# Thirty chunks of a delta-rule attention layer: six chunks in the loop body instead of one

**Profile.** One profiled execution on the slowest core, in us unless ns is written; L12 is line 12 of the kernel. 1 busy time (PEld: TensorE's weight loads), 2 busy tenths in 40 slices (PEclk: granted clock), 3 DMA queues, 4 the chain that ended last, 5 costly groups with the idle time before them and its releaser, 6 DMA issues.

```text
span 3549.2 us, 86916 instructions
## 1 busy us (share of the span) xinstructions
PE 3291.3 (93%) x23968; PEld 2920.5 (82%) x24096; DVE 2714.1 (76%) x8720; ACT 2423.9 (68%) x5922; POOL 2145.0 (60%) x5380
## 2 busy tenths in 40 slices
PE   4999999999999999999999999999999999999986
PEld 4888888888888888888888888888888888888875
DVE  4777777877777777778787777777778777778773
ACT  3777667767767766777776777676677676677662
POOL 3766666666656656666666666666666666566660
PEclk8999999999999999999999999999999999999996
DMA  4111111111111111111111111111111111111110
GB/s 173 42 37 40 41 34 39 38 36 36 41 37 33 41 39 36 35 42 35 36 45 36 34 42 35 36 42 39 34 42 35 36 37 44 35 35 43 36 41 4
DMA packets 424188, 143.89 MB, mean 41 GB/s; under 512 B 211168, under 2 KB 421664, under 8 KB 423200
## 3 DMA queue, kind: packets, MB, share of 16 engines
q1 hardware_dynamic: 423712, 139.83, 15.1%
HBM read 93.11 MB, written 46.66 MB: 39 GB/s over the span
## 4 chain that ended last, share of the span: by engine, by line
PE 71%; ACT 13%; issue 8%; DVE 4%; POOL 2%; DMA 2%; DVEq 0%; SPq 0%; ACTq 0%; POOLq 0%
PE bF L464 9%; PE bB L635 6%; PE bQ L545 5%; PE bXT L553 4%; ACT L809 4%; PE bF L475 3%; PE bB L691 3%; PE bS L602 3%; PE bF L477 3%; PE bB L685 3%; PE bD L617 3%; PE bS L610 3%; PE bS L594 3%; PE bX L558 2%; PE bD L595 2%
## 5 line engine op out<-in xcount | busy, mean ns | idle before, releaser
L1103 DVE SCALAR_TENSOR_TENSOR Y<-bF,Cv,Y 128x127 f32<-128x127 f32 (+2 forms) x3072 | 852.0, 339 | 33.9 <-ACT Y L826 29.0
L464 PE MATMUL bF<-XnT,Wqkv 128*128 128x128 f32 x4096 | 556.5, 286 | 0.5 <-ACT XnT L945 0.5
L464 PEld LDWEIGHTS bF<-XnT,Wqkv 128*128 128x128 f32 x4096 | 530.1, 202 | 9.5 <-issue 2.1
L826 ACT ACTIVATE Y<-bF,Cv 128x128 f32<-128x128 f32 x1024 | 387.7, 456 | 151.4 <-PE bF L464 107.4
L896 ACT ACTIVATE XiT<-bXT 128x512 fp32r<-128x512 f32 x384 | 228.7, 596 | 296.2 <-PE bXT L553 295.1
L1531 POOL TENSOR_TENSOR Tp<-Tp 32x64 f32<-32x64 f32 (+2 forms) x768 | 361.3, 470 | 60.2
L1146 DVE TENSOR_TENSOR Qi<-bQ,Cf 128x512 fp32r<-128x512 f32 x384 | 264.0, 687 | 97.6 <-PE bQ L545 96.4
L809 ACT ACT_TABLE_LOAD x257 | 329.7, 1283 | 5.4 <-PEq L1615 0.7
L553 PE MATMUL bXT<-Qi,Xi 128*128 128x128 f32 x1536 | 301.9, 319 | 2.4 <-DVE Qi L1146 2.4
L553 PEld LDWEIGHTS bXT<-Qi,Xi 128*128 128x128 f32 x1536 | 222.1, 192 | 96.2 <-DVE Qi L1146 47.3
L1524 POOL TENSOR_TENSOR Tp<-Yb,Tm 32x64 f32<-32x64 f32 (+1 forms) x384 | 276.9, 721 | 30.1
(11 more groups left out here) (198 smaller groups left out, 9272.2 us busy)
## 6 DMA issues: line engine op xcount, KB each, us to landing
DL<-Ln SPq DMA_DIRECT2D x128, 256.0 KB, 2.2
XiT<-DX SPq DMA_DIRECT2D x128, 256.0 KB, 2.8
Xi<-DX SPq DMA_DIRECT2D x128, 256.0 KB, 3.2
DX<-Yb SPq DMA_DIRECT2D x256, 32.0 KB, 1.8
Xf<-x SPq DMA_DIRECT2D x32, 128.0 KB, 3.2
Wqkv<-wqkv SPq DMA_DIRECT2D x4, 1024.0 KB, 17.1
Cb<-DL SPq DMA_DIRECT2D x128, 32.0 KB, 1.9
Xr<-x SPq DMA_DIRECT2D x32, 128.0 KB, 2.9
```

The lines of the kernel that those rows point to most:

```text
L464: last = mm(bank[:, i, :], Wqkv[:, k, c:c + P], XnT[:, k, :], start=(k == 0), stop=(k == KT - 1))
L826: last = op(Y[:, tile, :], bank[:, i, :], ACT.Identity, scale=c[:, TAPS - 1:TAPS], bias=c[:, TAPS:TAPS + 1])
L1103: last = stt(y, bank[:, i, 0:P - shift], Cv[:, g * TILES + tile, n:n + 1], y, ALU.mult, ALU.add)
```

**Old kernel.**

| | before |
|---|---|
| time, median of 3 runs | 3548.47 us (3543.68 to 3554.87) |
| profiled execution, its own time | 3551.05 us |
| its span | 3549.2 us |
| mean granted TensorE clock | 0.963 of full speed |
| busy: PE, PEld (weight load) | 3291.3 us (93%), 2920.5 us (82%) |
| busy: DVE, ACT, POOL | 2714.1 us (76%), 2423.9 us (68%), 2145.0 us (60%) |
| chain that ended last | PE 71%, ACT 13%, issue 8%, DVE 4%, POOL 2%, DMA 2% |
| instruction fetches (DMA queues of kind instruction) | 457 packets, 3.74 MB and 19 packets, 0.31 MB |

**Computes.**

```python
mixed = silu(causal_conv4(hidden @ Wqkv.T + bqkv) + conv_b)      # q, k, v of every token
beta, g = sigmoid(hidden @ Wb.T + bb), -exp(A_log) * softplus(hidden @ Wa.T + ba + dt_bias)
def step(state, inp):                                            # one token after another
    q_t, k_t, v_t, g_t, b_t = inp
    state = state * exp(g_t)[..., None, None]
    kv_mem = einsum('bhk,bhkv->bhv', k_t, state)
    delta = (v_t - kv_mem) * b_t[..., None]
    state = state + k_t[..., None] * delta[:, :, None, :]
    return state, einsum('bhk,bhkv->bhv', q_t, state)
core = rmsnorm(outs) * norm_w * silu(hidden @ Wz.T + bz)
x = x + layernorm(core @ Wout.T + bout)
# then: 16 experts, the 8 best of each token weighted, plus a shared expert
x = x + layernorm(shared + (sum_e w_e * expert_e(x @ Wdown.T)) @ Wup.T)
```

**Change tried.** The loop runs five times instead of thirty, and its body holds six chunks, one after the other, with the chunk's number worked out from the loop's register. The items, their order on each engine, their semaphores and the values that they wait for are the same. The code of the loop is six times as long.

```diff
             for g in range(GROUPS):
                 item((0, g), "cafis" + "p" * (g > 0))
-            with eng.Fori(1, chunks - 1) as t:
-                for g in range(GROUPS):
-                    item((t, g), "cafispe")
+            steps = next(n for n in (6, 5, 3, 2, 1) if (chunks - 2) % n == 0)
+            with eng.Fori(0, (chunks - 2) // steps) as i:
+                for k in range(steps):
+                    for g in range(GROUPS):
+                        item((i * steps + k + 1, g), "cafispe")
             for g in range(GROUPS):
                 item((chunks - 1, g), "afi"[g:3] * (g == 0) + "fi" * (g == 1) + "i" * (g == 2) + "spe")
```

**Outcome.** The edit saved 3.6% of the run time.

| | before | after |
|---|---|---|
| time, median | 3549.74 us (3543.68 to 3554.87) | 3419.94 us (3415.88 to 3422.00) |
| ratio, 95% interval | 1 | 0.9636 (0.9624 to 0.9648) |
| profiled span | 3549.2 us | 3417.3 us |
| mean granted TensorE clock | 0.963 | 0.984 |

What follows compares the result with a forecast made beforehand. TensorE was taken to bound the loop between back edges. Idle time of 3.0 plus clock loss of 2.4 us gave at most 5.4 us an edge, taken as 4.7; 25 x 4.7 = 118, 3548 - 118 = 3430 us, range 3400 to 3475.

Steps and rivals of the forecast that it cites:

- The bound between edges: Inside a chunk, away from back edges, TensorE bounds the loop: busy 6.70 of 6.75 us at full clock.
- The number of stops: At the loop's back edges, VectorE's 29 gaps, 77.7 us in all; the change removes 25 back edges and adds no work.
- Idle time of TensorE: Behind each back edge TensorE waits for Sse, 2.25 us, and Tt, 0.8 us, together 3.0 us an edge.
- The clock: After each gap TensorE's clock falls from 2.4 to 1.2 GHz, costing 2.1 us plus up to 0.7 us, taken as 2.4.
- The discount: At each back edge 4.7 us taken instead of at most 5.4, as TensorE is not the bound everywhere behind it.
- The cause: At the back edge VectorE stands still 3.09 us after its branch, until the code at the jump's target arrives.
- The other side: Long straight code fetched late too: 3.1 us gaps at 25 old boundaries, one more inside each chunk; about 3620 us; slower 0.03.

**Why the prediction was right, and where its cause was only half of it.**

**Main cause.** At every back edge VectorE and ScalarE both stand still while the code at the jump's target is fetched, 2.7 to 3.2 us for VectorE and 2.5 to 2.8 us for ScalarE over the 29 edges. That the stop is the fetch is read from the trace: one to three packets of code move in each one looked at, and where the branch is not taken VectorE goes on after 0.12 us. TensorE has other work for only part of that time, idles, and comes back at a granted clock of 0.50, which is 1.2 instead of 2.4 GHz, as behind the edge at 1690 us:

```profile
1695.00:1700.00 5.00, 4.76 (x21) 4.45 (x23) 4.03 (x14) 3.17 (x11) 2.91 (x11) 0.50 0.04 12
```

With six chunks in the body 25 of the 29 such stops are gone: 129.8 us, 5.19 us each. Both engines have to be relieved for it. With only VectorE's loop at six chunks the kernel took 3573.74 us, with all loops but VectorE's at six 3553.92 us, with just VectorE's and ScalarE's 3418.35 us, against 3546.2 us without any (median of the kernel before in that comparison).

**The bound between edges.** The prediction took TensorE as the bound inside a chunk and the back edge as the exception. Right: at and behind a former boundary inside the body TensorE is busy 6.59 and 6.66 of 6.75 us at full clock.

**The number of stops.** It counted 25 stops fewer of 29. Right: VectorE's idle time with nothing to wait for went from 77.7 us in 29 gaps to 11.4 us in 4.

**Idle time of TensorE, forecast 3.0 us an edge.** Measured 2.7 us: idle time over the whole span fell by 67.7 us, divided by 25. The two waits of TensorE that the forecast was added up from, for VectorE's results Sse and Tt, lost 78.7 us (88.1 to 9.4), 3.1 us an edge. TensorE's own stop ahead of each remaining edge, for which the forecast had no term, put 8.0 us back in 4 times.

**The clock, forecast 2.4 us an edge** (2.1 us behind the edge from one window at 0.69, and part of the 0.7 us in the window that held the edge). Measured 2.6 us: the same 23968 matmuls were busy for 64.2 us less, divided by 25. The mean granted clock rose from 0.963 to 0.984.

**The discount.** The full sum was 5.4 us an edge, and 4.7 us was taken, on the ground that TensorE might not be the bound everywhere behind the edge. The two measured parts add up to 5.3 us of span and the times give 5.19 us. So most of the discount was not due, which is 12 of the 118 us that were forecast; 3419.94 us lies inside the range of 3400 to 3475 us. The two terms read the price of an edge from what TensorE loses there, and that holds whatever engine makes it wait. So the size came out although the cause was read from one engine alone.

**The cause, only half right.** The prediction followed the chain of waits and the two waits of TensorE, all of which name VectorE, and said nothing of ScalarE. At the edge at 1798 us ScalarE branches 0.5 us after VectorE and comes back 0.04 us before it. That gap was hidden in a wait for VectorE's Sse. But a second stop of ScalarE, a few operations behind each jump, stood in the waits of the kernel before under its own name, with the same count of 29:

```profile
POOL HG L1455 <- issue: 61.1, 29, 2.3
...
ACT Y L826 <- issue: 44.1, 29, 2.0
```

That this did no harm was luck: the change relieves all engines at once. Had it been made in VectorE's loop alone, this reading would have forecast most of the gain and the chip would have shown a loss of 0.7%.

**The other side.** The strongest way to a slower kernel was that long straight code would be fetched late too. It was not: the clock stays at 1.00 in all windows of 6.75 us from 1600 to 2038.75 us of the changed kernel, which hold four inner boundaries, and with all thirty chunks in the body the kernel took 3401.38 us. The time of 3620 us given to this rival was too low by the prediction's own price: one more stop in each of thirty chunks at 4.7 us makes 141 us, about 3690 us. What did get dearer is TensorE's own branch, from 0.2 to 3.4 us, since six chunks no longer stay in its instruction memory (211 packets of its code against 19). It happens a few times, and TensorE's idle time with nothing to wait for ahead of bS is 8.0 us in all. Leaving the loops of TensorE, GpSimd and the DMA queue's engine at one chunk gave no measurable gain (3418.35 us, interval of the ratio 0.9623 to 0.9655, against 0.9624 to 0.9648).

**Left open.** Why VectorE's loop alone at six chunks is slower than none, by about 27 us, was not tested. The trace shows TensorE's wait moved from VectorE's results (88.1 us) to ScalarE's Kn (100.6 us), which is 12 us of it. ScalarE's second stop grew from 44.1 to 53.6 us, and the mean clock is the same (0.964 against 0.963), so the clock does not explain it. No kernel relieved ScalarE's loop alone. Of a stop of VectorE by itself, about 1.4 us lie behind the landing of the code, and nothing here says what they hold. The gap's length was not varied, for instance with an edge at another place in the chunk.

**What to carry to other kernels.**

Look for an idle entry with nothing to wait for whose count is the number of the loop's back edges (here 29), and price an edge by what the bounding engine loses there, idle time and slower clock together, not by the length of the gap. When engines run their own loops and branch at about the same time, relieve all whose results the bounding engine needs right behind the edge: here VectorE left behind, or ScalarE, held the whole price (3553.92 and 3573.74 us), while GpSimd, whose 29 stops stand in the same list, held none of it (3418.35 us). A gap may hide behind another engine's gap, so look at each engine's branch and its next instruction before you say which one matters.

**What the runs showed of the hardware that was not expected.**

- A TensorE loop of one chunk (1502 matmuls and weight loads, besides waits and register instructions) jumps back in 0.2 us with no new code fetched. One of six takes 3.4 us. VectorE, with 8720 / 32 = 273 operations a chunk and 394 recorded instructions in all, stops for 2.7 to 3.2 us at a jump of one chunk already. At the last branch, which is not taken, it goes on after 0.12 us.
- The stops lie side by side without making each other longer: with VectorE alone jumping, one packet of code moves in its gap and the median gap is 2.75 us; with ScalarE jumping beside it, three packets move and it is 2.78 us.
- Code moves in packets of 8 KB for one queue and of 16 KB for the other, the one that grew with TensorE's body (19 to 211 packets).
- ScalarE stops twice at an edge, the second time a few operations on: 2.50 us and then 1.28 us in the edge shown.
- The six-chunk body needed fewer 8 KB packets than the one-chunk body (294 against 457): each jump fetches code anew that straight code fetches once.
